# Eight cores of Trainium2, windowed attention with a strain-based weight and a feed-forward layer: two rounds of logits under one tanh and one combination, the causal mask added by a matrix product, and a new placement of all steps

## The chip, the cores and the metric

The kernel runs on the 8 cores of one Trainium2 chip. Each core works on one of the 8 sequences, with nothing exchanged between them. A time is the device time in microseconds (us) of the slowest core. The engines of a core are called PE (TensorE, matrix products), DVE (VectorE), ACT (ScalarE), POOL (GpSimd) and SP (SyncE, whose queue issues most transfers). Each runs its own instructions strictly in their order and waits on semaphores.

## The reference

One sequence has T = 512 tokens of C = 256 channels. The attention has 16 heads; a token looks at itself and the 63 before it (64 offsets). The weight of an offset comes from the difference of two 16-wide displacements.

```python
disp = (x @ W_disp.T)                 # 16 heads x 16
strain = disp_win - disp              # the 64 offsets of each token
fused = strain @ strain_fused_w.T + strain_fused_b      # 32: bond 16, damage 16
pos_feat = rel_pos_emb @ pos_proj_w.T
bond_logits = gelu(bond_feats + pos_feat) @ bond_out_w.T
damage = sigmoid(gelu(damage_feats) @ damage_out_w.T + damage_out_b)
logits = bond_logits - damage * 10.0
logits = where(cmask, logits, -inf)   # offsets ahead of the first token
weights = softmax(logits)             # over the 64 offsets
out = einsum(weights, val_win) @ c_proj_w.T
x = layernorm(x + out)
x = layernorm(x + ffn(x))             # W1, W2 rounded to -1, 0, 1; 1024 wide, GELU
```

## The kernel before

**Units, rounds and blocks.** The tokens are 4 blocks of 128. A unit is 4 of the 64 offsets for the 128 tokens of a block and all 16 heads, laid out as 128 rows (4 offsets x 32 features) by 2048 columns. So a block has 16 units, and there are 64. For each unit, DVE (heads 0 to 8) and POOL (heads 9 to 15) subtract the features of now from those of the past (`strain`) into a slot of `ring`, which has 7; ACT takes the GELU in place; PE multiplies by the output weights (`unit_logits`) into a PSUM bank `lg_ps`. A round is 4 units whose logits collect in one bank; a block has 4 rounds. Before the change two banks `lg_ps` take turns.

**From logits to weights.** DVE copies a round's bank to `lg_sb` (`logits_out`), PE transposes it into the bank `lt_ps` (`turn_logits`), ACT takes the tanh of the damage half (`damage_tanh`; the sigmoid is written as a tanh), DVE forms bond - 5 tanh into `E_` (`combine`). For block 0 POOL adds the mask (`mask_round`). With four rounds done, DVE takes the maximum over the offsets and subtracts it, ACT takes the exp, and the result goes to memory at a skew and comes back as a band of 128 positions (`skew`, `load_bands`, on SP's queue). PE transposes the band (`turn_band`), DVE copies it, and PE multiplies with the values (`weigh_values`). Then follow projection, layer norm, the feed-forward layer (`hidden`, ACT's `hidden_gelu`, `feed_out`) and the second norm.

**The features.** Block 0's past and now features are made in place. Those of blocks 1 to 3 go a longer way: `displacement(b)` and `features(b)` on PE, `features_out` on DVE, then SP's queue writes them to memory and reads them back shifted into `past` and `now`; blocks 0 and 1 in a first part, 2 and 3 in a second. Unit 16, the first of block 1, needs the first part. DVE also rounds w1 and w2 to -1, 0, 1 in eight pieces (`ternary`).

**What sets the order.** Every engine's program is one loop over steps. At a step each engine issues what tables of numbers (`TANH_AT`, `COMBINE_AT`, `FEAT_AT` and so on) list for it, and then its part of a unit: PE and ACT unit g, DVE and POOL unit g + 5 (`LEAD`). A number is relative to the end of a round or block, or is the step itself. `keep_warm` issues products into `lg_ps` whose results nobody reads.

## Time and profile before

| | |
|---|---|
| time, median of 3 runs | 203.34 us (203.09 to 203.65) |
| the profiled execution | 204.71 us |
| its span on the slowest core | 203.0 us (all cores: 198.5 to 203.0) |
| busy share of the span | PE 86%, DVE 76%, ACT 73%, POOL 68% |
| mean granted TensorE clock, slowest core | 0.924 of full speed |

The span is the time from a core's first to its last instruction. The units take the middle of it, from 11 to about 161 us; behind it are the softmax of block 3 and two feed-forward layers. A share is a mean over stretches that differ. The granted clock is 1.00 at 2.4 GHz and 0.50 at 1.2 GHz.

### The profile page before, as it was taken

How to read it: one execution, taken by the hardware profiler on the slowest of the kernel's cores; microseconds unless marked ns; L12 is line 12 of the kernel's file. 1: busy time of each engine (PE TensorE's matmuls, PEld its weight loads, DVE VectorE, ACT ScalarE, POOL GpSimd, SP SyncE). 2: the span in 40 equal slices, each digit the busy share in tenths (PEclk: the TensorE clock that was granted, in tenths of full speed). 3: DMA queues.
4: the chain of work that ended last, by engine and by line, in shares of the span. 5: the costliest groups of instructions: out<-in, count | busy, mean ns of one | idle time of the engine just before them, and what ended most of it. 6: DMA issues, size and time to landing. Idle time of an engine off the chain costs nothing.

```text
span 203.0 us, 3912 instructions; the slowest of 8 cores (198.5 to 203.0 us)
## 1 busy us (share of the span) xinstructions
PE 174.6 (86%) x1450; PEld 102.9 (51%) x1450; DVE 154.7 (76%) x213; ACT 148.8 (73%) x115; POOL 137.9 (68%) x97
## 2 busy tenths in 40 slices
PE   7739998939929918999789999998799999999991
PEld 6406553513413403244356655442394689998990
DVE  3399699699899999889999899989973497055202
ACT  2169999929989999979998999999999244400020
POOL 4699999289999999699999699949991001010101
PEclk9975799975995996799999999999999999999999
DMA  4999118929999273000000460000065001620000
GB/s 109 185 270 251 45 38 161 215 72 196 198 220 278 93 182 111 3 0 5 0 0 3 103 203 33 0 0 3 3 145 193 3 0 45 191 79 29 0 0 26
DMA packets 14787, 18.74 MB, mean 92 GB/s; under 512 B 1424, under 2 KB 11952, under 8 KB 14768
## 3 DMA queue, kind: packets, MB, share of 16 engines
q1 hardware_dynamic: 14336, 17.97, 36.4%
q10 hardware_dynamic: 432, 0.52, 0.9%
q8 instruction: 11, 0.18, 0.4%
...
## 4 chain that ended last, share of the span: by engine, by line
PE 51%; DVE 22%; issue 12%; DMA 7%; SPq 3%; DVEq 1%; POOL 1%; ACT 1%; POOLq 0%; ACTq 0%
PE lg_ps L842 19%; DVE ring L600 10%; PE sum_ps L981 4%; PE turn_ps L889 4%; PE sum_ps L906 3%; PE lt_ps L856 3%; DVE now_ps L650 3%; DMA now<-features 3%; PE lg_ps L990 3%; DMA pt_sb<-dispT 2%; DVE turn_ps L621 2%; PE sum_ps L968 2%; DMA features<-band 2%; PE turn_ps L968 2%; PE sum_ps L788 2%
## 5 line engine op out<-in xcount | busy, mean ns | idle before, releaser
L544 POOL TENSOR_TENSOR ring<-past,now 128x896 f32<-128x896 f32 (+7 forms) x64 | 125.4, 2001 | 8.6 <-DMA now<-features 4.6
L425 ACT ACTIVATE ring<-ring,posb 128x2048 f32<-128x2048 f32 (+7 forms) x64 | 117.5, 1893 | 3.3 <-POOL ring L544 3.0
L600 DVE TENSOR_TENSOR ring<-past,now_ps 128x1152 f32<-128x1152 f32 (+7 forms) x64 | 79.8, 1277 | 4.0 <-DMA now<-features 2.1
L842 PE MATMUL lg_ps<-ring,small 128*32 128x512 f32 (+14 forms) x512 | 69.7, 650 | 2.8 <-ACT ring L425 2.8
L554 POOL TENSOR_TENSOR rstd<-ve,minus_half 128x1 f32<-128x1 f32 x8 | 4.4, 551 | 49.0 <-DVE ve L703 49.0
L842 PEld LDWEIGHTS lg_ps<-ring,small 128*32 128x32 f32 x512 | 13.0, 117 | 26.5 <-issue 19.1
L856 PE MATMUL lt_ps<-ident,lg_sb 128*128 128x128 f32 x64 | 11.6, 310 | 8.4 <-DVE E_ L641 8.3
L856 PEld LDWEIGHTS lt_ps<-ident,lg_sb 128*128 128x128 f32 x64 | 7.6, 155 | 19.4 <-issue 18.8
L434 ACT ACTIVATE th<-lt_ps,half_bias 128x256 f32<-128x256 f32 x16 | 7.4, 463 | 11.8 <-PE lt_ps L856 11.7
L981 PE MATMUL sum_ps<-w,hT 128*128 128x256 f32 x64 | 14.9, 381 | 0.0
L449 ACT ACTIVATE hT<-sum_ps 128x512 f32<-128x512 f32 x4 | 2.4, 593 | 16.7 <-PE sum_ps L968 16.7
L699 DVE BATCH_NORM_STATS2 stats<-sum_ps 128x6 f32<-128x256 f32 x8 | 3.5, 431 | 13.1 <-PE sum_ps L981 11.7
L981 PEld LDWEIGHTS sum_ps<-w,hT 128*128 128x128 f32 x64 | 12.0, 190 | 2.4 <-ACT hT L449 0.8
L670 DVE COPY pt_sb<-turn_ps 128x512 f32<-128x512 f32 x12 | 8.3, 689 | 5.8 <-PE turn_ps L889 5.8
L592 DVE COPY lg_sb<-lg_ps 128x512 f32<-128x512 f32 x16 | 10.9, 684 | 0.5 <-PE lg_ps L842 0.5
L990 PE MATMUL lg_ps<-ident,ones 128*128 128x128 f32 x80 | 10.2, 276 | 0.0
L889 PEld LDWEIGHTS turn_ps<-ident,band 128*128 128x128 f32 x48 | 6.5, 196 | 6.8 <-issue 5.8
L990 PEld LDWEIGHTS lg_ps<-ident,ones 128*128 128x128 f32 x80 | 9.6, 192 | 0.1
L906 PEld LDWEIGHTS sum_ps<-V,pt_sb 128*64 128x64 f32 x192 | 6.4, 137 | 6.4 <-DVE pt_sb L670 4.2
L889 PE MATMUL turn_ps<-ident,band 128*128 128x128 f32 x48 | 8.8, 308 | 0.8 <-DVE w L623 0.7
L808 PE MATMUL now_ps<-shift,group_w 32*128 32x256 f32 x48 | 4.6, 397 | 5.3 <-DVE ring L600 5.3
L670 DVE COPY pt_sb<-now_ps 128x512 f32<-128x512 f32 x4 | 2.7, 689 | 7.6 <-PE now_ps L889 7.3
...
## 6 DMA issues: line engine op xcount, KB each, us to landing
...
now<-features SPq DMA_DIRECT2D x4, 224.0 KB, 11.8
```

What stands on the lines that cost most here:

```text
L425: nc.scalar.activation(v, v, ACT.Gelu, bias=posb[:, u:u + 1]).then_inc(gelu_done, 1)
L544: nc.gpsimd.tensor_tensor(to, before, at, ALU.subtract).then_inc(diff_pool, 1)
L592: nc.vector.tensor_copy(lg_sb[:, r % 2, :], lg_ps[r % 2][:]).then_inc(lg_evac, 1)
L600: nc.vector.tensor_tensor(to, before, at, ALU.subtract).then_inc(diff_dve, 1)
L670: nc.vector.tensor_copy(pt_sb[:, n % 2, :, :].rearrange("p h t -> p (h t)"), band_bank(b, n)).then_inc(pt_evac, 1)
L842: ins = nc.tensor.matmul(lg_ps[r % 2][32 * hg:32 * hg + 32, :].rearrange("p (h t) -> p h t", h=HPG)[:, :, lo:P], wlog[:, s, :], ring[:, g ...
L856: ins = nc.tensor.transpose(to[:, h // 2, h % 2, :, :, :], lg_sb[:, r % 2, h * P:(h + 1) * P], ident[:])
L889: ins = nc.tensor.transpose(band_bank(b, n)[:, h * P:(h + 1) * P], band[:, n // 2, :, n % 2 * HPG + h], ident[:])
L906: ins = nc.tensor.matmul(weigh_bank(b)[W * half:W * (half + 1), VW * head:VW * (head + 1)], pt_sb[:, n % 2, h, W * half:W * (half + 1)], V ...
L968: ins = nc.tensor.matmul(h, w1[:, c, f * P:(f + 1) * P], x1T[:, c, :], start=False, stop=(f % 4 == 3 and c == CC - 1))
L981: ins = nc.tensor.matmul(y, hT[:, f, :], w2[:, f, :], start=False, stop=(f == FC - 1))
L990: nc.tensor.matmul(lg_ps[0][:, 0:P], ones[:], ident[:], start=True, stop=True)
```

## The change

- Rounds 0 to 13 are taken two at a time. `lt_ps` becomes two banks; a half of the heads has one bank, and the two rounds of a pair lie side by side in each. One tanh and one combination of 512 columns serve both. Rounds 14 and 15 stay single.
- `lg_ps` becomes one bank instead of two. A round's first unit waits until DVE has copied the round before.
- The mask of block 0 is a product: ahead of each of its four rounds PE multiplies `mask` (16 rows) by `bond_row` into `lg_ps`, and the units add to it. POOL's four additions, and DVE's two memsets of the banks, are gone.
- A step is now a quarter of a unit (`BEAT`), and all tables are new. The ternary rounding is placed in eight pieces of one each instead of four of two.
- The last block's two band loads are split in four pieces of 32 rows each, which load 96 of the 128 positions.

```diff
+PAIRED = 14
+BEAT = 4
+def logit_rounds(k):
+
+    return range(2 * k, 2 * k + 2) if 2 * k < PAIRED else range(PAIRED // 2 + k, PAIRED // 2 + k + 1)
...
-        lg_ps = [ps("lg_ps0"), ps("lg_ps1")]
-        lt_ps = ps("lt_ps")
+        lg_ps = ps("lg_ps")
+        lt_ps = ctx.enter_context(nc.psum_tensor("lt_ps", [P, 2, 512], F32))
...
+        def band_pieces(b):
+
+            if b < TB - 1:
+                return ((slice(0, P), slice(0, BAND)),)
+            return [(slice(q * QUAD, (q + 1) * QUAD), slice(q % 2 * QUAD, q % 2 * QUAD + W + QUAD)) for q in range(P // QUAD)]
...
-            def damage_tanh(r):
-                act.wait_ge(lt_full, r + 1)
-                wait(act, logit_done, r - 1)
-                nc.scalar.activation(th[:, r % 2, :, :], logits_of(1), ACT.Tanh, bias=half_bias[:], scale=0.5).then_inc(tanh_done, 1)
+            def damage_tanh(k):
+                rounds = logit_rounds(k)
+                act.wait_ge(lt_full, rounds.stop)
+                wait(act, logit_done, rounds.start)
+                nc.scalar.activation(tanh_of(rounds), logits_of(rounds, 1), ACT.Tanh, bias=half_bias[:], scale=0.5).then_inc(tanh_done, 1)
...
-            def mask_round(q):
-                pool.wait_ge(logit_done, q + 1)
-                e = by_offset(0, slice(0, PARTS))[:, :, RW * q:RW * (q + 1), :]
-                off = mask[:, RW * q:RW * (q + 1)].unsqueeze(1).unsqueeze(3).to_broadcast([P, PARTS, RW, SLOTH])
-                nc.gpsimd.tensor_tensor(e, e, off, ALU.add).then_inc(masked, 1)
...
+                to = E_[:, b % 2, :, RW * SLOTH * q:RW * SLOTH * (q + len(rounds))]
+                nc.vector.scalar_tensor_tensor(out=to, in0=tanh_of(rounds), scalar=-5.0, in1=logits_of(rounds, 0),
+                                               op0=ALU.mult, op1=ALU.add).then_inc(logit_done, len(rounds))
...
+                if g % GRP == 0:
+
+                    wait(pe, lg_evac, r)
+                    if b == 0:
+                        nc.tensor.matmul(lg_ps[:].rearrange("p (h t) -> p h t", h=HPG), bond_row[:].rearrange("p g n -> p (g n)"),
+                                         mask[:, RW * r:RW * r + P].unsqueeze(1).to_broadcast([RW, HPG, P]), start=True, stop=False)
                 pe.wait_ge(gelu_done, g + 1)
-                if g % GRP == 0:
-
-                    wait(pe, lg_evac, r - 1)
...
-                wait(pe, logit_done, r)
+                wait(pe, logit_done, r - r % 2 if r < PAIRED else r)
```

**PE, the first units.** Before the change PE's program at the first units reads as follows. `ring` to `lg_ps` is a unit's logits (four products), `xp` to `sum_ps` the displacements of a block, `shift` with `diag_w` to `turn_ps` its features; the first of those, of 8 columns, is block 0's.

```order
L842 MATMUL lg_ps<-ring,small 32x4x80 x4
L842 MATMUL lg_ps<-ring,small 32x4x76 x4
L800 MATMUL turn_ps<-shift,diag_w 128x8 x2
L842 MATMUL lg_ps<-ring,small 32x4x72 x4
L788 MATMUL sum_ps<-xp,pt_sb 128x128 x4
L842 MATMUL lg_ps<-ring,small 32x4x68 x4
L800 MATMUL turn_ps<-shift,diag_w 128x256 x2
L788 MATMUL sum_ps<-xp,pt_sb 128x128 x4
```

After it, at the same place:

```order
L814 MATMUL turn_ps<-shift,diag_w 128x8 x2
L802 MATMUL sum_ps<-xp,pt_sb 128x128 x4
L855 MATMUL lg_ps<-mask,bond_row 128x512
L859 MATMUL lg_ps<-ring,small 32x4x80 x4
L859 MATMUL lg_ps<-ring,small 32x4x76 x4
L802 MATMUL sum_ps<-xp,pt_sb 128x128 x4
L859 MATMUL lg_ps<-ring,small 32x4x72 x4
L814 MATMUL turn_ps<-shift,diag_w 128x256 x2
L859 MATMUL lg_ps<-ring,small 32x4x68 x4
L802 MATMUL sum_ps<-xp,pt_sb 128x128 x4
L814 MATMUL turn_ps<-shift,diag_w 128x256 x4
```

Block 0's features and block 1's displacements have moved ahead of unit 0, block 1's features from behind unit 3 to behind unit 2, those of blocks 2 and 3 to behind unit 3.

**DVE, ahead of unit 16.** Before the change DVE does this from unit 13 to unit 17. `ring` is its part of a unit, `lg_sb` a copy of logits, `V` a copy of values, the pair to `turn_ps` and `w` a piece of ternary rounding.

```order
L600 TENSOR_TENSOR ring<-past,now_ps 128x9x124
L592 COPY lg_sb<-lg_ps 128x512
L600 TENSOR_TENSOR ring<-past,now_ps 128x9x120
L585 COPY band<-turn_ps 128x4x128
L600 TENSOR_TENSOR ring<-past,now_ps 128x9x116
L628 COPY V<-sum_ps 128x32x16
L621 TENSOR_SCALAR turn_ps<-w,tern 128x512
L623 SCALAR_TENSOR_TENSOR w<-w,tern,turn_ps 128x512
L621 TENSOR_SCALAR turn_ps<-w,tern 128x512
L623 SCALAR_TENSOR_TENSOR w<-w,tern,turn_ps 128x512
L600 TENSOR_TENSOR ring<-past,now_ps 128x1152 x2
L641 SCALAR_TENSOR_TENSOR E_<-th,lt_ps 128x2x128
```

After it, from unit 10 to unit 17:

```order
L641 TENSOR_SCALAR turn_ps<-w,tern 128x512
L643 SCALAR_TENSOR_TENSOR w<-w,tern,turn_ps 128x512
L621 TENSOR_TENSOR ring<-past,now_ps 128x9x100
L613 COPY lg_sb<-lg_ps 128x512
L621 TENSOR_TENSOR ring<-past,now_ps 128x1152
L621 TENSOR_TENSOR ring<-past,now_ps 128x9x124
L621 TENSOR_TENSOR ring<-past,now_ps 128x9x120
L621 TENSOR_TENSOR ring<-past,now_ps 128x9x116
L641 TENSOR_SCALAR turn_ps<-w,tern 128x512
L643 SCALAR_TENSOR_TENSOR w<-w,tern,turn_ps 128x512
L648 COPY V<-sum_ps 128x32x16
L621 TENSOR_TENSOR ring<-past,now_ps 128x1152 x2
```

The features are copied out further ahead, one piece of rounding is left directly ahead of unit 16 and two stand before unit 11 (one is shown), and the first combination is no longer behind unit 17.

**PE, the last units.** Before the change PE's program from unit 61 on reads as follows. `band` to `turn_ps` is a band transpose, `V,pt_sb` a value product, `lg_sb` to `lt_ps` the transposes of a round's logits, `ident,ones` the products of `keep_warm`.

```order
L842 MATMUL lg_ps<-ring,small 32x512 x4
L906 MATMUL sum_ps<-V,pt_sb 64x17 x8
L889 MATMUL turn_ps<-ident,band 128x128 x4
L842 MATMUL lg_ps<-ring,small 32x512 x4
L906 MATMUL sum_ps<-V,pt_sb 64x17 x8
L889 MATMUL turn_ps<-ident,band 128x128 x4
L856 MATMUL lt_ps<-ident,lg_sb 128x4x2x16 x4
L906 MATMUL sum_ps<-V,pt_sb 64x17 x16
L856 MATMUL lt_ps<-ident,lg_sb 128x4x2x16 x4
L990 MATMUL lg_ps<-ident,ones 128x128 x2
L917 MATMUL turn_ps<-ident,o_sb 128x128 x2
L924 MATMUL sum_ps<-xt,ident 128x256
```

After it, from unit 62 on:

```order
L859 MATMUL lg_ps<-ring,small 32x512 x4
L906 MATMUL turn_ps<-ident,band 128x128 x4
L923 MATMUL sum_ps<-V,pt_sb 64x17 x8
L859 MATMUL lg_ps<-ring,small 32x512 x4
L923 MATMUL sum_ps<-V,pt_sb 64x17 x8
L873 MATMUL lt_ps<-ident,lg_sb 128x4x2x16 x4
L1007 MATMUL lg_ps<-ident,ones 128x128 x4
L934 MATMUL turn_ps<-ident,o_sb 128x128 x2
L941 MATMUL sum_ps<-xt,ident 128x256
L1007 MATMUL lg_ps<-ident,ones 128x128 x2
L956 MATMUL sum_ps<-vp,oT_sb 128x256 x2
L873 MATMUL lt_ps<-ident,lg_sb 128x4x2x16 x4
```

Behind the last unit there were three rounds' transposes (two in the rows, one further on), one band transpose and three value products; now there are two rounds' transposes and one value product. Round 13 is turned between units 57 and 58, and the last band transpose and two value products have moved ahead of the last unit.

## Rows read from the trace of the kernel before

**Rows 1.** Busy us by stretch: PE, PEld, DVE, ACT, POOL, then PEclk, DMA, GB/s
```profile
13.00:22.00 9.00, 8.03 (x45) 3.97 (x46) 8.51 (x12) 8.89 (x11) 9.00 (x8) 0.50 0.81 243
24.00:41.00 17.00, 15.89 (x123) 8.30 (x122) 13.73 (x21) 17.00 (x12) 12.73 (x7) 1.00 0.67 134
41.00:57.00 16.00, 12.69 (x76) 5.00 (x76) 15.30 (x17) 11.01 (x9) 15.66 (x10) 0.79 0.82 156
57.00:79.00 22.00, 13.89 (x80) 4.74 (x80) 21.58 (x24) 21.94 (x15) 21.76 (x12) 0.80 0.74 194
79.00:95.00 16.00, 15.41 (x149) 6.52 (x150) 13.95 (x18) 14.88 (x9) 14.36 (x7) 0.84 0.01 2
95.00:151.00 56.00, 51.50 (x427) 27.59 (x428) 53.08 (x65) 54.21 (x40) 50.73 (x28) 1.00 0.16 42
```

**Rows 2.** Groups by line and form: busy us, mean ns of one, idle before
```profile
L544 POOL TENSOR_TENSOR ring<-past,now 128x896 f32<-128x896 f32 x49 | 101.7, 2116 | 8.4 <-DMA now<-features 4.6 <-PE lg_ps L842 3.8
L425 ACT ACTIVATE ring<-ring,posb 128x2048 f32<-128x2048 f32 x49 | 95.0, 1994 | 1.6 <-POOL ring L544 1.5
L434 ACT ACTIVATE th<-lt_ps,half_bias 128x256 f32<-128x256 f32 x16 | 7.4, 463 | 11.8 <-PE lt_ps L856 11.7
L641 DVE SCALAR_TENSOR_TENSOR E_<-th,lt_ps 128x256 f32<-128x256 f32 x16 | 6.6, 414 | 0.2 <-ACT th L434 0.2
L621 DVE TENSOR_SCALAR turn_ps<-w,tern 128x512 f32<-128x512 f32 x8 | 6.0, 750 | 0.1
L550 POOL TENSOR_TENSOR E_<-E_,mask 128x256 f32<-128x256 f32 x4 | 2.6, 642 | 0.0
```

**Rows 3.** Timeline of ACT: start us, us, operation, idle before it
```profile
45.17 0.47 ACT L434 ACTIVATE th<-lt_ps,half_bias 128x256 f32<-128x256 f32 x1 [3.79 <-PE lt_ps L856]
...
50.00 5.78 ACT L425 ACTIVATE ring<-ring,posb 128x2048 f32<-128x2048 f32 x3
...
150.59 7.67 ACT L425 ACTIVATE ring<-ring,posb 128x2048 f32<-128x2048 f32 x4
```

**Rows 4.** Timelines of DVE, SP's queue and POOL, up to unit 16
```profile
12.09 0.48 DVE L728 MEMSET lg_ps<- 128x512 f32 x1 [0.18 <-DVE posb L726]
...
23.22 0.69 DVE L585 COPY band<-turn_ps 128x512 f32<-128x512 f32 x1 [0.50 <-PE turn_ps L800]
...
23.94 1.77 SPq L388 DMA_DIRECT2D features<-band  x4
...
40.95 1.35 DVE L600 TENSOR_TENSOR ring<-past,now_ps 128x1152 f32<-128x1152 f32 x1 [2.14 <-DMA now<-features]
...
41.34 2.08 POOL L544 TENSOR_TENSOR ring<-past,now 128x896 f32<-128x896 f32 x1 [4.61 <-DMA now<-features]
```

**Rows 5.** Timeline of PE, first units, low clock and full clock
```profile
13.94 2.57 PE L842 MATMUL lg_ps<-ring,small 128*32 128x320 f32 x16 [2.76 <-ACT ring L425]
...
18.51 2.08 PE L788 MATMUL sum_ps<-xp,pt_sb 128*128 128x128 f32 x8
...
44.05 1.08 PE L856 MATMUL lt_ps<-ident,lg_sb 128*128 128x128 f32 x4 [3.28 <-DVE E_ L641]
...
61.80 5.31 PE L842 MATMUL lg_ps<-ring,small 128*32 128x512 f32 x24
...
135.76 2.78 PE L842 MATMUL lg_ps<-ring,small 128*32 128x512 f32 x24
```

**Rows 6.** Timelines of PE and ACT behind the last unit
```profile
159.97 1.07 PE L842 MATMUL lg_ps<-ring,small 128*32 128x512 f32 x8
...
165.57 0.63 PE L856 MATMUL lt_ps<-ident,lg_sb 128*128 128x128 f32 x4
...
169.79 0.63 ACT L440 ACTIVATE E_<-E_ 128x512 f32<-128x512 f32 x1 [1.78 <-DVE E_ L665]
...
171.82 0.39 PE L962 MATMUL sum_ps<-chunk_row,bias_parts 96*128 96x512 bf16 x1
```

**Rows 7.** The last band loads: SP's queue, PE, issue times, time to landing
```profile
174.03 1.61 SPq L376 DMA_DIRECT2D band<-band_scratch  x2
...
178.11 1.06 PE L889 MATMUL now_ps<-ident,band 128*128 128x128 f32 x8
...
L376 SPq DMA_DIRECT2D band<-band_scratch x8: 320/326/327, 72.5 to 175.3; - x8
...
DMA to landing us min/median/max: 2.1/4.9/5.4
```

220 lines of the change are left out of this document (110 added, 110 removed).

## The prediction, made before the changed kernel ran

> **What bounds the kernel now.** I read first the busy time by stretch [rows 1]. From 57 to 79 us ScalarE (ACT), VectorE (DVE) and GpSimd (POOL) are each busy for over 21.5 of 22 us; from 95 to 151 ACT is busy for 54.2 of 56, DVE for 53.1, TensorE (PE) for 51.5. No engine has much to give: removing work from one alone moves the end only until the next one binds. The reader should look for two other things: idle stretches that all engines share, and serial stretches. [rows 1] has one of the first kind: from 41 to 57 ACT is busy for only 11.0 of 16 us. The end, 164 to 203, is of the second kind.
>
> Then the groups by line [rows 2]. A unit costs POOL 2.12 us, ACT 1.99, DVE 1.35 [rows 4]; three ACT units issued back to back take 5.78 us and four 7.67, 1.92 each [rows 3]. A block of 16 units is therefore, on ACT, 16 x 1.92 = 30.7 plus tanh, exp and GELU. A sum for ACT is a sum for the middle of the kernel.
>
> Then the waits. ACT's longest in the middle is 3.79 us at 41.4, ahead of the second tanh, for PE's transposes [rows 3]. PE had waited 3.28 us for DVE's first combination [rows 5], and DVE and POOL had waited 2.14 and 4.61 us for the features that come back through memory [rows 4]. So the cause is the chain of features: block 1's were copied out at 23.22 to 23.91, the queue sent them at 23.94, and unit 16 began on POOL at 41.34 [rows 4].
>
> **The change, part by part.**
> *Features sooner.* PE now does the first feature product and block 1's displacements before unit 0, where it sat idle for 2.76 us [rows 5], and block 1's features right behind unit 2. Counted from PE's restart: before, 13.94 to the copy's start at 23.22, 9.3 us, which held four units, two feature products and one displacement. Now it can restart about 2 us sooner, loses one of those units and gains a displacement (2.08 at the low clock) and a mask product. A 512-column unit takes 2.78/3 = 0.93 us at the full clock and 5.31/3 = 1.77 at the low one [rows 5], and a mask product of 512 columns is bounded by the same two. At the low clock, as before (0.50 from 13 to 22 us [rows 1]), that is 9.3 + 2.1 + 1.8 - 1.1 = 12.1 us from 12.0, 0.9 later than before; at the full one about half of it, and the copy comes some 4 us sooner, as DVE allows. I take the middle, 1.6 sooner. ACT is busy without a gap from 24 to 41 [rows 1], and ended unit 15 at 45.17 - 3.79 = 41.4; less a tanh's 0.36, it can start unit 16 at 41.0 where it did at 45.5 (45.17 and a tanh): at most 4.5 us. DVE limits it. It was done with its work at 40.95 - 2.14 = 38.8 [rows 4]; the two memsets go (0.48 each, -1.0 [rows 4]), a third piece of ternary rounding (two instructions of 0.75 [rows 2], +1.5) is now ahead of unit 16, and it may wait up to 3 us for the second displacement at the low clock. Between no wait and 3 us I take 1.5, which lets unit 16 start 1.5 us later than ACT could: -3.0, bounds -4.5 and 0.
> *Pairs.* Nine tanh instead of 16 (0.46 us for 256 columns [rows 2], 0.36 from start to start). The trace has no 512-column tanh. From below it costs as one of 256 does, 0.46; from above as two, 0.93. I take 0.59, as the nearest fixed cost and twice the columns give, 0.49 start to start: six pairs in the loop, 2.9 instead of 12 x 0.36 = 4.3, -1.4. DVE's combination (0.41 [rows 2]) saves less, 0.1 a pair. ACT's saving is partly lost in waits for others: -1.0, bounds -1.4 and 0.
> *Mask on PE.* POOL loses four additions of 0.64 [rows 2], 2.6 us: nothing, POOL waited 4.61 for the features. PE gets four products, 0.93 to 1.77 each, 3.7 to 7.1 us. They stand in block 0, whose end PE spends waiting (3.28 before 44.05 [rows 5], and 57 to 79 it is busy for 13.9 of 22 [rows 1]): 0, bounds 0 and +1.5, which it costs if the ring of seven slots runs dry.
> *One bank for a round's logits.* PE can't start a round before DVE has copied the last one: 0.69 us for 512 columns [rows 4], plus DVE's turn. The order puts transposes, value or feed-forward products between nearly all rounds, so that the copy is hidden; between rounds 3 and 4 it is bare, and there PE has slack. If the cover were gone, 15 x 0.8 = 12 us. I take +0.5, bounds 0 and +5.
> *Softmax of block 0 later.* Its exp stands behind unit 27 and not unit 25, and PE's band transposes behind it: two units of 1.92, less what was gained ahead. +1.0, bounds 0 and +2.
> *The tail.* Before, three turns of transposes, tanh and combination follow each other through one bank, the last transposes at 165.57, 5.6 us behind the last unit's start at 159.97; PE started block 2's feed-forward at 171.82, 10.8 us behind the end of that unit (159.97 + 1.07) [rows 6]. Now round 13 is turned before unit 58, and two turns remain. I walk the new order from the unit's end: value product 0.6, transposes 0.6, tanh 0.5, combination 0.4 to 2.1; behind the projection and the last transposes 3.8 more to 5.9; tanh and combination 6.9; the maximum over the last round, both subtractions and the copy of the tokens, 2.8: 9.7 if ACT and DVE are not late, about 8.6 since DVE is then ahead of PE. -2.2. But one band transpose, two value products and one round's transposes, 2.4 us, now stand before the last unit. The waits of PE before it (95 to 151: 4.5 us idle [rows 1]) cover a part: +1.0. Together -1.2, bounds -4 and +1.5.
> *The last load in eight pieces.* The queue issued the two loads in 1.61 us, they landed in 2.1 to 5.4, and PE took the band up at 178.11 directly behind other work, without a wait [rows 7]. Eight issues of 0.33 [rows 7] and waits between them put the fourth piece about 1.3 us later, with a quarter of the bytes gone: 0, bounds -0.5 and +1.5. In the Trainium skill (DMA: Bandwidth & Descriptors) a transfer has a fixed cost of about 2 us, and many small ones should be made into one. The trace's shortest, 2.1 us, agrees; by that rule alone the pieces overlap their fixed costs and the sum stays.
>
> Sum: -3.0 - 1.0 + 0 + 0.5 + 1.0 - 1.2 + 0 = -3.7. The profiled execution took 204.71 us (its span is 203.0, 1.7 lie around it), 1.4 more than the median of the runs, 203.34, to which I apply the difference: 199.6 us.
>
> **Rivals.**
> *The head gives nothing* (chance 0.14): PE stays at the low clock, the features' copy starts at 24.1 instead of 23.2, and DVE with its extra rounding holds ACT. Then -0.7 of the sum remains: 202.6. For it: the low clock from 13 to 22 us, though the idle time ahead of it is now shorter. Against it: ACT's wait of 3.79 was for a combination that now stands far behind.
> *Everything fits* (0.12): ACT goes from unit 15 to 63 with few waits; -4.5, -1.4 and -3 in the tail: 194.4. Against it: DVE is loaded like ACT.
> *The single bank decides* (0.14, slower): each round costs PE the copy and DVE's delay before it is reached. PE is busy for 15.4 of 16 us from 79 to 95 [rows 1] and has nothing to spare. Without its own term the sum is -4.2, so that it decides from 4.2/11 = 0.38 us in each of the 11 rounds behind 41 us; at 0.55, 6.0 us, the time is 205.2. The Trainium skill (TensorE: Matmul & The Clock Gate, A second HAM failure mode) says that short PE waits at PSUM banks between groups of products can bring the clock down. The trace has no drop from 95 to 151, though 4.5 us of waits lie there [rows 1]. At the low clock each unit would cost 0.84 us more [rows 5], so that one drop of four units costs 3.4 and puts the time near 203.0.
> *The later exp decides* (0.08): block 0's exp comes two whole units later, 3.8 us instead of my 1.0, and PE waits for its bands, with the ring full behind it: -0.9, 202.4; with a head of -2 instead of -3, 203.4, no change. Against it: DVE has done more of its rounding by then.
>
> The forecast has the rest, 0.52, with a range of its own from 197.5 to 201.8. The bound for "no change" is 0.3%, 0.6 us, about what a measurement of this kernel can tell. Below 196.2 or above 204.0 I leave 2 in 10. Faster: the forecast, everything fits, and most of the first rival, 0.74; the same, from the first and the last rival, 0.09; slower, the single bank and half of the last, 0.17.
>
> **What would show it.** Block 1's features copied out before 22.5 us and unit 16 on ACT before 43.5 instead of 45.5; ACT's idle time between 41 and 57 under 3 us; a 512-column tanh at 0.59; the mask products of 0.9 to 1.8 us; PE's idle time ahead of a round's first unit under 0.3 us in the mean; the exp of the last softmax under 9.0 us behind the start of the last unit's products on PE (before 169.79 - 159.97 = 9.8 [rows 6]); no wait for the last bands. Wrong would be: the clock at its low level for longer than before, PE waiting for the copies of the logits in blocks 2 and 3, or the eight pieces landing behind PE's feed-forward products.

## The result: slower, and the profile after

The changed kernel took 208.35 us (median of 4 executions, 207.62 to 213.26) beside 203.50 of the kernel before on the same chip (203.09 to 204.10). The ratio is 1.022, with a 95% interval from 1.018 to 1.027: 2.2% slower, where 1.8% faster was forecast, and outside the range of 196.2 to 204.0. Medians are over all executions, while ratios leave out those in which one die was disturbed and those over 1.5% above the fastest of the same kernel (the 213.26 is one, through a single core that took 211.4 us).

The time is that of the slowest core, so I read the cores first. The view lists each core's span and mean granted TensorE clock.

```profile
core 0: 201.9 us, clock 0.954
core 1: 205.9 us, clock 0.971
core 2: 203.4 us, clock 0.945
...
```

Two things are to be seen. The mean clock is not lower than before (over the executions' eight cores 0.961, 0.942 before), so the loss is no loss of mean clock. And the slowest core stands 4 us above the median one. Over the executions that the ratios count (those of before beside the first experiments) the median core went from 200.2 to 201.9, and the slowest from 202.0 to 205.9: less than half of the loss is common to all cores, the rest is a wider spread.

Core 1, the slowest of this profile, is late from its first unit on. ACT's first three units, first on core 1, then on core 5:

```profile
15.05 3.74 ACT L452 ACTIVATE ring<-ring,posb 128x1280 f32<-128x1280 f32 x3 [1.51 <-POOL ring L573]
```
```profile
12.27 3.73 ACT L452 ACTIVATE ring<-ring,posb 128x1280 f32<-128x1280 f32 x3 [1.51 <-POOL ring L573]
```

On the seven other cores unit 0 begins at 11.6 to 13.1 us. One such late core (15.1 to 15.9 us) is also in the traces of runs 9, 13 and 15 below; run 13 has the head of the kernel before, so this lateness is not the change's alone. Core 1's rows show a granted clock of 1.00 up to 41 us, although its products up to 23 us take as long as those at 0.50 in [rows 5] (2.05 us for eight displacement products, 2.08 there); its mean of 0.971 is probably too high.

Busy time by stretch on the slowest core (core 5 before, core 1 now), columns as in [rows 1]:

```profile
24.00:41.00 17.00, 14.77 (x102) 7.46 (x98) 15.66 (x24) 14.70 (x13) 13.59 (x9) 1.00 0.74 135
41.00:57.00 16.00, 10.88 (x74) 4.62 (x78) 15.14 (x18) 14.76 (x9) 14.29 (x8) 0.89 0.82 155
...
95.00:151.00 56.00, 52.09 (x419) 28.50 (x420) 49.13 (x58) 50.38 (x34) 48.83 (x26) 0.97 0.14 38
```

From 41 to 57 us ACT is busy for 14.8 us where [rows 1] had 11.0: the hole that the change aimed at is closed. But it opened elsewhere. From 24 to 41 ACT is busy for 14.7 of 17 us (17.0 before), from 95 to 151 for 50.4 (54.2 before), where POOL and DVE are less busy too (48.8 and 49.1, before 50.7 and 53.1). The waits say for whom (engine, what it waited with, for whom; us in total, times, longest):

```profile
POOL ring L573 <- PE lg_ps L859: 13.2, 8, 4.5
...
ACT th L462 <- PE lt_ps L873: 6.4, 3, 3.2
...
PE lg_ps L859 <- DVE lg_sb L613: 6.0, 2, 3.8
...
ACT ring L452 <- DVE ring L621: 5.7, 9, 1.2
```

POOL waited 3.8 us for PE's freed ring slots before [rows 2] and waits 13.2 now. ACT's wait for transposes shrank (11.7 to 6.4, most of the rest behind the last unit), and in its place ACT waits nine times for a unit from DVE. PE has a new wait of its own for the copies of the logits. ACT's timeline has the first of its waits for DVE, ahead of units 10 and 11:

```profile
34.32 1.69 ACT L452 ACTIVATE ring<-ring,posb 128x1664 f32<-128x1664 f32 x1 [1.22 <-DVE ring L621]
36.77 1.63 ACT L452 ACTIVATE ring<-ring,posb 128x1600 f32<-128x1600 f32 x1 [0.76 <-DVE ring L621]
```

Ahead of units 10 to 12 ACT waits so on seven of the eight cores, 1.9 us in the mean of all (4.5 and 3.7 on cores 2 and 7); in the kernel before it waits there on none. PE's timeline shows both of the new things on it, the mask products and the bare copies:

```profile
15.46 2.05 PE L802 MATMUL sum_ps<-xp,pt_sb 128*128 128x128 f32 x8
17.44 2.07 PE L855 MATMUL lg_ps<-mask,bond_row 16*128 16x512 f32 x2
19.44 2.31 PE L859 MATMUL lg_ps<-ring,small 128*32 128x320 f32 x16
...
48.45 1.12 PE L855 MATMUL lg_ps<-mask,bond_row 16*128 16x512 f32 x2
49.50 3.48 PE L859 MATMUL lg_ps<-ring,small 128*32 128x512 f32 x32
56.79 5.34 PE L859 MATMUL lg_ps<-ring,small 128*32 128x512 f32 x32 [3.81 <-DVE lg_sb L613]
...
65.94 1.93 PE L859 MATMUL lg_ps<-ring,small 128*32 128x512 f32 x16 [2.15 <-DVE lg_sb L613]
```

and DVE's timeline why the first of these copies came late:

```profile
50.80 3.88 DVE L621 TENSOR_TENSOR ring<-past,now_ps 128x1152 f32<-128x1152 f32 x3 [0.76 <-PE lg_ps L859]
54.61 0.75 DVE L641 TENSOR_SCALAR turn_ps<-w,tern 128x512 f32<-128x512 f32 x1
55.39 0.75 DVE L643 SCALAR_TENSOR_TENSOR w<-w,tern,turn_ps 128x512 f32<-128x512 f32 x1
56.05 0.68 DVE L613 COPY lg_sb<-lg_ps 128x512 f32<-128x512 f32 x1
```

PE had ended the round at 49.50 + 3.48 = 52.98. The copy stood behind three units of the ring and a piece of ternary rounding, and began at 56.05. With two banks PE could have gone on into the other one, since ACT had unit 16 ready. All eight cores have these two waits, 3.8 to 4.0 us ahead of unit 16 and 1.7 to 2.2 ahead of unit 20, four have 0.5 us ahead of unit 12, and none has one in blocks 2 and 3. Behind the first of them the granted clock is low on every core, for 3.4 us (6.8 on core 2); on core 1 (columns as in [rows 1]):

```profile
57.40:60.80 3.40, 3.40 (x24) 0.87 (x16) 3.37 (x4) 3.40 (x3) 3.40 (x2) 0.50 1.12 229
```

The kernel before has two such stretches on each core between 54 and 84 us, so that its clock is the lower one there (0.80 from 57 to 79 us and 0.84 from 79 to 95 in [rows 1], 0.92 and 1.00 now on core 1).

The table puts the whole course in one view: the start of a unit on ACT, the median over the eight cores of each profiled run, in us. "To the end" is from unit 63's start to the start of the last normalisation, as a difference of the two medians. The last two columns are experiments that follow.

```
                  before  changed  head only  no mask
unit 12             33.5     35.3       33.5     33.8
unit 16             44.1     42.6       43.5     41.1
unit 24             60.8     61.0       59.6     58.1
unit 40             96.5     97.9       95.0     96.2
unit 48            117.9    119.2      117.0    117.3
unit 60            147.5    151.0      146.3    148.5
unit 63            153.2    156.6      152.0    154.2
to the end          44.4     42.6       44.5     42.8
```

The changed kernel is 1.5 us ahead at unit 16, has lost that by unit 24, is 3.4 behind at unit 63, and wins 1.8 back in the tail. Behind the last unit (164.77 here, 159.97 in [rows 6]) the exp comes 8.7 us later than the start of that unit's products (9.8 before) and block 2's feed-forward 9.7 (11.85 before):

```profile
164.77 1.07 PE L859 MATMUL lg_ps<-ring,small 128*32 128x512 f32 x8
...
174.45 0.39 PE L979 MATMUL sum_ps<-chunk_row,bias_parts 96*128 96x512 bf16 x1
...
180.74 1.09 PE L906 MATMUL now_ps<-ident,band 128*128 128x128 f32 x8
```
```profile
173.49 0.63 ACT L468 ACTIVATE E_<-E_ 128x512 f32<-128x512 f32 x1 [1.38 <-DVE E_ L683]
```
```profile
176.99 3.61 SPq L402 DMA_DIRECT2D band<-band_scratch  x8
```

### The profile page after: what moved, and what is told of

The parts are those of the page before. It is cut to its first block, busy times and chain, and to the rows that moved or that the text cites. A ratio compares the mean times of both kernels' runs of the same rounds, so it can differ in the third digit from the quotient of the medians.

```text
span 205.9 us, 3913 instructions; the slowest of 8 cores (200.5 to 205.9 us)
## 1 busy us (share of the span) xinstructions
PE 178.4 (87%) x1458; PEld 106.5 (52%) x1458; DVE 153.1 (74%) x204; ACT 148.5 (72%) x108; POOL 136.3 (66%) x94
## 4 chain that ended last, share of the span: by engine, by line
PE 51%; DVE 21%; issue 14%; DMA 10%; ACT 1%; DVEq 1%; SPq 0%; POOLq 0%; POOL 0%; ACTq 0%
PE lg_ps L859 15%; DVE ring L621 10%; DMA band<-band_scratch 4%; PE turn_ps L906 4%; DMA band_scratch<-E_ 3%; PE sum_ps L998 3%; PE sum_ps L802 3%; PE lg_ps L1007 3%; PE sum_ps L923 3%; PE now_ps L822 2%; DMA pt_sb<-dispT 2%; DVE now_ps L668 2%; PE sum_ps L985 2%; PE turn_ps L985 2%; PE lt_ps L873 2%
## 5 line engine op out<-in xcount | busy, mean ns | idle before, releaser
L573 POOL TENSOR_TENSOR ring<-past,now 128x896 f32<-128x896 f32 (+7 forms) x64 | 125.6, 1997 | 16.2 <-PE lg_ps L859 13.2
L859 PE MATMUL lg_ps<-ring,small 128*32 128x512 f32 (+14 forms) x512 | 64.5, 612 | 6.0 <-DVE lg_sb L613 6.0
L859 PEld LDWEIGHTS lg_ps<-ring,small 128*32 128x32 f32 x512 | 13.2, 114 | 32.5 <-issue 18.5
L717 DVE BATCH_NORM_STATS2 stats<-sum_ps 128x6 f32<-128x256 f32 x8 | 3.4, 429 | 11.8 <-PE sum_ps L998 10.6
L873 PEld LDWEIGHTS lt_ps<-ident,lg_sb 128*128 128x128 f32 x64 | 7.1, 141 | 7.9 <-issue 6.3
L873 PE MATMUL lt_ps<-ident,lg_sb 128*128 128x128 f32 x64 | 9.8, 280 | 1.4 <-DVE lg_sb L613 0.8
L462 ACT ACTIVATE th<-lt_ps,half_bias 128x512 f32<-128x512 f32 (+1 forms) x9 | 5.6, 626 | 6.4 <-PE lt_ps L873 6.4
L891 PE MATMUL sum_ps<-vp,xp 128*128 128x256 f32 x32 | 8.5, 412 | 1.9 <-DVE V L648 1.9
L891 PEld LDWEIGHTS sum_ps<-vp,xp 128*128 128x128 f32 x32 | 6.2, 204 | 6.4 <-DVE V L648 3.8
## 6 DMA issues: line engine op xcount, KB each, us to landing
band_scratch<-E_ SPq DMA_DIRECT2D x4, 512.0 KB, 11.8
now<-features SPq DMA_DIRECT2D x4, 224.0 KB, 11.7
```

The lines of the kernel that those rows point to most:

```text
L573: nc.gpsimd.tensor_tensor(to, before, at, ALU.subtract).then_inc(diff_pool, 1)
L859: ins = nc.tensor.matmul(lg_ps[32 * hg:32 * hg + 32, :].rearrange("p (h t) -> p h t", h=HPG)[:, :, lo:P], wlog[:, s, :], ring[:, g % SLOTS ...
L873: ins = nc.tensor.transpose(to[:, h // 2, h % 2, :, :, :], lg_sb[:, r % 2, h * P:(h + 1) * P], ident[:])
L891: ins = nc.tensor.matmul(sum_ps[:, i * C:(i + 1) * C], xp[:, c, W * kb:W * kb + P], wv[:, c, :], start=(c == 0), stop=(c == CC - 1))
```

## The experiments

All times are medians; each ratio is against the kernel before on the same chip, with its 95% interval. To use the changed kernel's quarter steps in the kernel before, its tables were multiplied by four, which leaves its order as it was.

**1. One bank, on the kernel before.**
```
-                nc.vector.tensor_copy(lg_sb[:, r % 2, :], lg_ps[r % 2][:]).then_inc(lg_evac, 1)
+                nc.vector.tensor_copy(lg_sb[:, r % 2, :], lg_ps[0][:]).then_inc(lg_evac, 1)
...
-                    wait(pe, lg_evac, r - 1)
+                    wait(pe, lg_evac, r)
...
+OUT_AT = (0, -5, 4, 2, 4, -4, 0, 0, -1, -4, 1, 0, -4, -7, 20, 76)
```


> The kernel before, with one PSUM bank for the logits of all rounds, and the copies of the logits placed where the changed kernel has them (except that of the last round, which stays where it was; the idle products at the end wait for it). Nothing else is changed. If the single bank is the cause (theory B: PE cannot begin a round before DVE has copied the last one, and the ring runs dry behind it), this kernel is slower by most of what the change cost, +3 to +5 us, and PE's waits for the copies sum to over 5 us. If it is not (theory A: the new places of DVE's and PE's work in the middle are the cause), it is within 1 us of 203.5.

226.5 us, ratio 1.112 (1.108 to 1.117): far more than either theory said. On the slowest core:

```profile
ACT th L436 <- PE lt_ps L858: 20.2, 6, 8.4
DVE lg_sb L594 <- PE lg_ps L844: 17.8, 6, 9.9
PE lg_ps L844 <- DVE lg_sb L594: 16.5, 9, 5.4
```

DVE waits for PE to end a round (17.8 us), and PE for DVE to copy it (16.5).

**2. The changed operations at the old places.** All tables are those of the kernel before, times four, a pair standing where its second round stood; the copies stand as in run 1.
```
+TANH_AT = (28, 16, 44, 40, 28, 24, 140, 132, 120)
+COMBINE_AT = (28, 16, 40, 32, 28, 20, 96, 100, 112)
+TERN_AT = (44, 44, 80, 80, 92, 92, 108, 108)
...
```


> The changed kernel's operations (one bank, mask on PE, nine tanh and nine combinations, last bands in eight pieces) with all steps at the places of the kernel before, except the copies of the logits. Theory A (the places are the cause): 201 to 203.5, since the operations themselves save some ACT time. Theory B (the single bank, the mask and the wait for pairs are the cause): 207 to 209, as the changed kernel.

231.8 us, 1.139 (1.134 to 1.143). Theory A falls: for these operations the new places are a gain, of 23 us. At the old places it is the operations, with the early copies, that cost, as theory B had it, though B's number was far too small there. Whether single ones of the new places cost something is not shown by this.

**3. The head alone, on the kernel before.**
```
+DISP_AT = (0, 6, 13)
+DISP_OUT_AT = (0, 5, 15)
+FEAT_AT = (0, 11, 14, 14)
+FEAT_OUT_AT = (2, 11, 15, 18)
+ABS_AT = (11, 12, 18, 18)
+TOTAL_AT = (16,)
+TOTAL_OUT_AT = (18,)
```


> The kernel before with only the features' head placed as in the changed kernel: displacements, feature products, their copies, the weights' sizes and their total, in quarter steps. Both theories take the gain of the head as real (unit 16 on ACT about 1.5 us sooner): 201.5 to 202.5 if nothing takes it back; 203.5 if ACT loses it again to DVE in the units 8 to 12, where the changed kernel waits 1.9 us in the mean of the cores.

203.17 us, 0.998 (0.995 to 1.001), no change that can be measured, though the sign is that of the table above: 1.2 us sooner at unit 24 and at unit 63. In the time 0.7 or so is left of it, an amount that the interval does not tell from none.

**4. The ternary pieces at their old places, in the changed kernel.**
```
-TERN_AT = (19, 23, 41, 52, 65, 68, 81, 108)
+TERN_AT = (44, 44, 80, 80, 92, 92, 108, 108)
```


> The changed kernel with the eight ternary pieces at the places of the kernel before (44, 80, 92, 108, in pairs). Theory A, with the ternary pieces as the part of the places that makes DVE late: 206 to 207, one to two us less than the changed kernel's 208.3, and ACT's waits ahead of units 10 to 12 and 18 to 19 go from 2.5 us in all to under 1. Theory B: no change, 208.

214.0 us, 1.051 (1.047 to 1.055): wrong for both theories. Spread out and early the pieces are better placed than in pairs later, where DVE is 3.2 us late for unit 28. The wait ahead of units 10 to 12 stayed (some 2 us in the mean, all ahead of unit 12), so the rounding had not caused it; without the cost of the mask (run 9) it is gone.

**5 and 6. Is it the bank, or the place of the copies?** Run 5 is run 1 with its two banks kept, so that only the copies' places differ from the kernel before. Run 6 is run 1 (one bank) with every copy directly behind its round:
```
-OUT_AT = (0, -5, 4, 2, 4, -4, 0, 0, -1, -4, 1, 0, -4, -7, 20, 76)
+OUT_AT = (0, 0, 0, 0, 0, 0, 0, 0, 0, 0, 0, 0, -4, 0, 20, 76)
```


> The control of the first one-bank kernel: the kernel before with its two banks for the logits, and only the copies of the logits at the places that the changed kernel has (the last round's stays). If the early places of the copies cost, because VectorE waits in order for TensorE to end the round, this is near the 226.5 us of the one-bank kernel. If the bank itself costs (TensorE waits before a round, with the ring full behind it), this is under 206.

> The kernel before with one bank and each copy directly behind its round's last unit (never ahead of it, at most one step late), the last three as before where the order allows. If one bank can be had cheaply with mild places: 205 to 210. If the cost is in the bank, or in the in-order queue of VectorE wherever the copy stands, 215 to 227.

Run 5: 210.8 us, 1.037 (1.032 to 1.042). Run 6: 220.7 us, 1.084 (1.076 to 1.092). So at the old places the early copies cost 7.5 us by themselves and the single bank 15.3 more ((1.112 - 1.037) x 203.3); milder places leave it at +17 in all. Among the longest waits of run 5's slowest core there is none of PE for the copies; DVE's is there:

```profile
DVE lg_sb L594 <- PE lg_ps L844: 11.4, 6, 3.6
```

**7. No mask products** (the causal mask is left out, so block 0's values differ).
```
-                    if b == 0:
-                        nc.tensor.matmul(lg_ps[:].rearrange("p (h t) -> p h t", h=HPG), bond_row[:].rearrange("p g n -> p (g n)"),
-                                         mask[:, RW * r:RW * r + P].unsqueeze(1).to_broadcast([RW, HPG, P]), start=True, stop=False)
...
-                        start=(g % GRP == 0 and b > 0), stop=(g % GRP == GRP - 1))
+                        start=(g % GRP == 0), stop=(g % GRP == GRP - 1))
```


> The changed kernel without the four mask products on TensorE (the causal mask is left out, so the output differs; all else as it is). My theory: they cost where TensorE is behind, in the first rounds at the low clock (2.0 us at 17.5) and before units 4, 8 and 12; without them ACT's waits at units 10 to 12 (1.9 us in the mean) shrink, and the time goes from 208.3 to 206.5 to 207.5. If the mask is free as I predicted, 208.

Ratio 1.0055 (1.001 to 1.010), where the changed kernel has 1.022: 0.017 x 203.3 = 3.4 us for four products, by the two intervals 2.1 to 4.7. The ratio rests on four of ten executions, since most of the others stood over 1.5% above the fastest; the median of all ten is 205.70 us, 1.013 of the kernel before, and by the medians of all executions the products cost 2.2. They last 1.12 to 2.07 us, some 5.4 in all, so a good part of it reaches the end. The table shows the place: 1.5 us at unit 16, 2.9 at unit 24, 2.4 at unit 63. So do two other readings of the traces: block 1's features are copied out from 18.7 to 19.9 us (20.2 to 25.3 with the products), and ACT's waits for DVE ahead of units 10 to 12 are gone on all cores.

**8. The pairs split in two**, the tanh as shown, the combination likewise.
```
-                nc.scalar.activation(tanh_of(rounds), logits_of(rounds, 1), ACT.Tanh, bias=half_bias[:], scale=0.5).then_inc(tanh_done, 1)
+                for r in rounds:
+                    one = range(r, r + 1)
+                    nc.scalar.activation(th_of(r), logits_of(one, 1), ACT.Tanh, bias=half_bias[:], scale=0.5).then_inc(tanh_done, 1)
```


> The changed kernel with each pair's tanh and combination split in two of 256 columns, back to back at the pair's place. Prices the shared instruction alone: seven tanh more of about 0.36 us from start to start instead of 0.57 a pair is 7 x 0.15 = 1.0 us more on ACT, and about 0.1 a pair on VectorE: 209 to 210. If sharing saves nothing in the middle, because ACT waits anyway, 208.3.

208.9 us, 1.015 (1.006 to 1.023, from two of four executions), an interval that overlaps the changed kernel's. Its ACT reaches unit 63 at 156.6, as the changed kernel's does. Sharing the instruction is worth nothing that can be measured here, though the interval is nearly 2 us wide to either side. A 512-column tanh takes 0.67 us, not 0.59:

```profile
L462 ACT ACTIVATE th<-lt_ps,half_bias 128x512 f32<-128x512 f32 x7 | 4.7, 669 | 0.4 <-PE lt_ps L873 0.4
```
```profile
L465 ACT ACTIVATE th<-lt_ps,half_bias 128x256 f32<-128x256 f32 x16 | 6.7, 461 | 6.6 <-PE lt_ps L878 6.6
```

**9. The mask in bf16.**
```
-        mask = sb("mask", RW, P + W - RW)
-        bond_row = sb("bond_row", RW, HG, QUAD)
+        mask = sb("mask", RW, P + W - RW, dtype=BF16)
+        bond_row = sb("bond_row", RW, HG, QUAD, dtype=BF16)
```


> The changed kernel with the mask and its one-hot rows in bf16 (the value that masks is rounded, to the same effect), so that each mask product is one pass instead of four. The run without the mask stood 3.4 us under the changed kernel. If it is the time of the product (1.05 to 2.0 us, bare ahead of a round's first unit) that costs, a product of some 0.4 us (a bf16 one of 96x512 takes 0.39 in the trace) gives most of it back: 205.5 to 206.5. If it costs because of what it waits for, or because the masked columns make the unit's work different, there is no gain: 208.3.

204.9 us, 1.010 (1.004 to 1.017, from two of six executions). The products' durations in ns (min/median/max), first of the changed kernel, then of this one:

```profile
L855 PE MATMUL lg_ps<-mask,bond_row x8: 587/692/1217, 17.4 to 49.0; 16*128 16x512 f32 x8
```
```profile
L855 PE MATMUL lg_ps<-mask,bond_row x4: 385/385/602, 13.7 to 43.5; 16*128 16x512 bf16 x4
```

Two instructions of 0.59 or more became one of 0.39, and 0.012 x 203.3 = 2.5 us came back with them (by the intervals 0.9 to 4.1; by the medians of all executions some 3). Since only the product's length was changed, it was its time on PE, not what it waits for. ACT's waits for DVE ahead of units 10 to 12 are at most 0.2 us here. POOL's wait for PE on core 4 went from 11.8 to 6.4 us (8.3 in run 7), first the changed kernel's row, then this one's:

```profile
POOL ring L573 <- PE lg_ps L859: 11.8, 10, 4.5
```
```profile
POOL ring L573 <- PE lg_ps L859: 6.4, 8, 2.3
```

**10 and 11. Two banks in the changed kernel, without and with the bf16 mask.** PSUM then has one bank left for the transposes, so the rounds go singly again, each one's combination ahead of the next one's transposes.
```
-        lg_ps = ps("lg_ps")
-        lt_ps = ctx.enter_context(nc.psum_tensor("lt_ps", [P, 2, 512], F32))
+        lg_ps = [ps("lg_ps0"), ps("lg_ps1")]
+        lt_ps = ps("lt_ps")
...
-PAIRED = 14
+PAIRED = 0
+TURN_AT = (7, 8, 12, 16, 11, 16, 14, 16, 22, 16, 16, 15, 4, 7, 17, 18)
+TANH_AT = (12, 14, 18, 28, 20, 26, 20, 30, 28, 22, 20, 24, 10, 40, 28, 26)
```


> The changed kernel with two banks for the logits again and one for the transposes, hence 16 single tanh and combinations, each placed between its round's transposes and the next ones; mask products in fp32 and all other places as changed. It differs from the unpaired run (208.9, of which the sharing is nothing) by the bank. If the one bank costs what is left in the middle, 204 to 206; if the places of the changed kernel already hide it, 208 to 209; if the extra waits between turns cost more than the bank gave, over 210.

> The same with the mask in bf16: the candidate to beat both. If the two costs add up, 3 us for the mask and 3 for the bank, 201 to 203; if both act through the same wait (the ring that runs dry behind TensorE), one of them alone gives all, 203 to 206.

223.6 us, 1.096 (1.089 to 1.102), and 219.1 us, 1.078 (1.074 to 1.082). The last case came about, for a reason that is mine: ACT waits in its order for transposes that I had placed too close ahead of each tanh.

```profile
ACT th L461 <- PE lt_ps L872: 30.8, 10, 5.2
POOL ring L572 <- PE lg_ps L858: 26.5, 15, 6.1
```

They say nothing of the bank. They suggest what the second bank of transposes is for: with it the wait between one round's combination and the next one's transposes goes; run 8 keeps that, and loses nothing by its single tanh. No run shows it by itself.

**12. The last band in two pieces.**
```
-            if b < TB - 1:
-                return ((slice(0, P), slice(0, BAND)),)
-            return [(slice(q * QUAD, (q + 1) * QUAD), slice(q % 2 * QUAD, q % 2 * QUAD + W + QUAD)) for q in range(P // QUAD)]
+            return ((slice(0, P), slice(0, BAND)),)
```


> The changed kernel with the last block's band loaded in two pieces as before, not in eight. On a core that ends early TensorE waited 0.45 us for the first pieces, on the slowest not at all. If the eight issues cost (1.6 us on the queue), 207.3 to 208; if the smaller transfers help, 208.5 to 209.5; if neither, as I predicted, 208.3.

208.0 us, 1.021 (1.016 to 1.026), beside 1.022: no difference that can be measured, as predicted.

**13. The mask products on the kernel before**, two banks, old places, GpSimd's additions removed.
```
+                    if b == 0:
+                        nc.tensor.matmul(lg_ps[r % 2][:].rearrange("p (h t) -> p h t", h=HPG), bond_row[:].rearrange("p g n -> p (g n)"),
+                                         mask[:, RW * r:RW * r + P].unsqueeze(1).to_broadcast([RW, HPG, P]), start=True, stop=False)
                 pe.wait_ge(gelu_done, g + 1)
```


> The kernel before with its two banks and places, and only the mask as fp32 products on TensorE, issued ahead of the wait for the unit's GELU. If the products cost because they stand behind the copy of a single bank (copy, product, unit, one after the other), here they run while TensorE would wait for a GELU: 203 to 204. If TensorE has no room for them in block 0 at all, 205 to 207.

204.98 us, 1.010 (1.007 to 1.013): 2.0 us for the products where nothing stands in front of them. So they cost on both kernels; whether more in the changed one (3.4) the intervals leave open. The first one, at the low clock, holds back unit 0's products, which start at 15.21 us instead of 13.94 [rows 5]:

```profile
13.31 1.97 PE L833 MATMUL lg_ps<-mask,bond_row 16*128 16x512 f32 x2 [1.99 <-DVE lg_ps L722]
15.21 2.31 PE L837 MATMUL lg_ps<-ring,small 128*32 128x320 f32 x16
```

**14. Head, and blocks 2 and 3 behind their logits, at the changed places, on the kernel before.** In every table columns 2 and 3 are the changed kernel's, 0 and 1 those of the kernel before, times four; rounds 12 to 15 stand as changed, and block 1's feed-forward products stand 4 to 14 quarter steps earlier than before, its last normalisation 20, which the order needs.
```
+MAX_AT = (24, 32, 13, 29)
+EXP_AT = (36, 48, 32, 34)
+BAND_AT = ((44, 52, 41, 42), (56, 56, 47, 42), (60, 64, 51, 46), (68, 68, 57, 49))
...
```


> The kernel before, two banks, mask on GpSimd, 16 single tanh, with the changed kernel's head and with its places of blocks 2 and 3 behind their logits (band, values, projection, feed-forward, early maximum, round 13 turned early, last rounds). If the head (-0.4) and the tail (-2) of the changed kernel can be had without its middle, 200.5 to 201.5, faster than both. If the places of the tail need the one bank's rhythm, ACT or DVE get late before unit 63 and it is 203 to 206.

208.7 us, 1.029 (1.026 to 1.032). At unit 52 it is 1.6 us ahead of the kernel before (124.2, 125.8), then ACT waits 2.1 to 3.0 us for round 12's transposes, and 7.0 behind the last unit, since with one bank of transposes round 14 must wait for round 13's combination, which stood behind the copies of the bands.

**15. The exps of blocks 0 and 1 one unit later**, with the bf16 mask; the band copies and value products move as the bands do, block 1's attention by 2 to 4.
```
-EXP_AT = (45, 37, 32, 34)
+EXP_AT = (49, 41, 32, 34)
-BAND_AT = ((45, 38, 41, 42), (45, 43, 47, 42), (49, 45, 51, 46), (62, 50, 57, 49))
+BAND_AT = ((49, 42, 41, 42), (49, 47, 47, 42), (53, 49, 51, 46), (62, 54, 57, 49))
...
```


> The changed kernel with the bf16 mask (204.9), and the exp of blocks 0 and 1 one unit later, where ScalarE waits 0.9 and 1.1 us for the subtraction, with the bands' steps behind it 4 quarter steps later. If those waits are really lost time of the bounding engine, 203 to 204; if the later bands make TensorE late by as much, 205 or more.

214.6 us, 1.056 (1.053 to 1.059), 9.4 us behind run 9 by the ratios. The two waits of 1 us were cheap; moving them made ACT wait for DVE at units 28 (4.2 us in the mean of the cores), 36 to 38 (4.1) and 42 (2.3), DVE being held by band copies whose products PE had not reached:

```profile
ACT ring L452 <- DVE ring L621: 13.4, 8, 4.6
DVE pt_sb L688 <- PE turn_ps L906: 12.1, 9, 3.8
```

**16. Head, and only the last rounds turned sooner, on the kernel before.** The last values of each table are rounds 12 to 15.
```
-OUT_AT = (4, 4, 8, 8, 0, 12, 8, 12, 16, 12, 4, 0, -4, 40, 64, 76)
-TURN_AT = (4, 20, 12, 16, 0, 20, 28, 24, 24, 20, 16, 12, 20, 48, 52, 56)
+OUT_AT = (4, 4, 8, 8, 0, 12, 8, 12, 16, 12, 4, 0, -4, 16, 25, 46)
+TURN_AT = (4, 20, 12, 16, 0, 20, 28, 24, 24, 20, 16, 12, 20, 23, 17, 22)
...
-EARLY_MAX_AT = (356,)
+EARLY_MAX_AT = (300,)
```


> The kernel before with the changed head, and of the tail only the last rounds: tanh 12 behind unit 60, round 13 turned between units 61 and 62, round 14 directly behind unit 63, so that one round instead of three is left to turn one after the other; the early maximum stands where VectorE waits for a band, and the last maximum behind block 2's normalisation. If TensorE's order behind the last unit sets the end (it has no idle time there from 147 to 163), the exp of the last softmax comes 1 to 2 us sooner and the time is 201 to 202; if the feed-forward of block 2 sets it whatever the exp does, 202.5 to 203.2.

208.7 us, 1.026 (1.022 to 1.029). I had put the early maximum and a copy of logits ahead of the last band copy, and PE stood still for 2.2 us behind them, where it had not waited before. The stretch of 7 us below at a clock of 0.55 costs at most 0.45 x 7 = 3.2 us more, an estimate. PE's timeline, and the stretches around it (columns as in [rows 1]):

```profile
164.25 1.11 PE L858 MATMUL lt_ps<-ident,lg_sb 128*128 128x128 f32 x4 [2.16 <-DVE lg_sb L594]
```
```profile
147.00:163.00 16.00, 14.72 (x137) 9.18 (x135) 8.04 (x15) 10.34 (x9) 3.22 (x3) 1.00 0.30 88
163.00:170.00 7.00, 5.75 (x32) 4.73 (x33) 3.22 (x7) 1.76 (x2) 0.00 (x0) 0.55 0.00 0
170.00:180.00 10.00, 9.93 (x82) 9.52 (x81) 3.73 (x9) 3.60 (x5) 0.55 (x1) 0.97 0.26 74
```

The granted clock is 1.00 up to 163 us and 0.55 in the next 7 (near 1.2 instead of 2.4 GHz). The Trainium skill (TensorE: Matmul & The Clock Gate, section "A second HAM failure mode") tells of a kernel in which frequent short idle times of PE between groups of products, as it goes through its PSUM banks, make the clock go to and fro. This stretch is akin to it, but a single wait of 2.16 us, for a copy that DVE makes, came before a single fall. In the changed kernel too each core's wait of 3.8 to 4.0 us at the one bank is followed by a stretch at 0.50, and yet its mean clock is the higher one.

**17 and 18. Head, and the normalisation of block 2 ahead of the last subtraction, on the kernel before.** Run 17 puts the copy of the tokens between the halves of the subtraction (steps 412 and 444), run 18 behind both (412 and 412).
```
-                    for parts in head_parts(b):
+                    for parts in head_parts(b) if b < TB - 1 else ():
                         less_maximum(b, parts)
+                for n in listed(step, LAST_SUB_AT):
+                    less_maximum(TB - 1, slice(n, n + 1))
...
+LAST_SUB_AT = (412, 444)
```


> The kernel before with the changed head (203.17, 0.2% faster), and in the tail on VectorE: last maximum, block 2's normalisation, first half of the subtraction, copy of the transposed tokens, second half (it was: maximum, both halves, normalisation, copy). The copy ends some 0.8 us sooner, the first exp starts 0.4 later. If the feed-forward products set the end (TensorE has no idle time from 170 to 183 there): 202.4 to 202.8. If the exp does (its band is just in time): 203.2 to 203.6.

> The same with both halves of the subtraction ahead of the copy of the tokens: normalisation 0.7 us sooner, the copy only 0.2 sooner, both exps 0.4 to 0.5 later. It has nearly nothing of the feed-forward's gain and all of the exp's loss: 203.2 if the exp has slack, 203.6 if it has none.

203.18 us, ratio 0.9966 (0.9935 to 0.9998), and 203.17 us, 0.9960 (0.9929 to 0.9990). They don't differ from each other, nor measurably from run 3. Run 17's DVE shows why the earlier normalisation bought nothing:

```profile
166.76 0.54 DVE L710 TENSOR_SCALAR xt<-sum_ps,mv,rstd 128x256 f32<-128x256 f32 x1
167.22 0.68 DVE L668 TENSOR_TENSOR E_<-E_,now_ps 128x512 f32<-128x512 f32 x1
169.14 0.42 DVE L715 COPY x1T<-turn_ps 128x256 f32<-128x256 f32 x1 [1.24 <-PE turn_ps L952]
```

and run 18's PE:

```profile
165.19 4.18 PE L995 MATMUL lg_ps<-ident,ones 128*128 128x128 f32 x36
169.21 0.38 PE L952 MATMUL turn_ps<-ident,xt 128*128 128x128 f32 x2
```

PE's products whose results nobody reads (4.18 us of them) stand ahead of the transposes of the tokens, and end when they end. Their number would have to be cut with the move; that wasn't tried. The kernel before has the same 4.18 us of them in the same place. These two are the best versions of the study: some 0.3 to 0.4% faster than the kernel before, by intervals that just leave out 1, and 2.6% faster than the changed kernel.

## Why the prediction was wrong, by its steps

- **The mask: predicted 0, measured +3.4.** This step failed. I had named the cover, "block 0, whose end PE spends waiting", and given it a ceiling of +1.5 from the ring running dry. But block 0's end isn't where the products are: they stand ahead of units 0, 4, 8 and 12, and there PE has the displacements and features to make, for which DVE waits in its order, and whose way back sets unit 16. The first product also lies at the low clock on seven cores (2.0 to 2.07 us, the other three mostly 1.12). So a product is longer than both bounds that I took from a unit's logits (0.93 and 1.77). Taken out (run 7) or made cheap (run 9) they give 3.4 and 2.5 us back, with intervals of some 1.3 and 1.6 us to either side; alone on the kernel before they cost 2.0 (run 13).
- **One bank: predicted +0.5, bounds 0 and +5.** This step failed too, in its reasoning. I counted on PE's order to hide the copy, and where it is bare, between rounds 3 and 4, on slack of PE. Just there, ahead of unit 16, PE waited 3.8 to 4.0 us for it on every core, and 1.7 to 2.2 ahead of unit 20. PE's order hides it when DVE comes at once; but DVE is in order as well, with up to seven units, rounding and bands in its queue. The copy before could stand up to four units late; with one bank it can't, and either DVE waits for the round to end or PE for the copy. At the old places that costs 7.5 for the copies and 15.3 for the bank (runs 1 and 5), more than the 12 that I gave as the cost without cover. At the changed places it has no measured price of its own, as runs 10 and 11 failed to isolate it. Without the mask the changed kernel is 1.0 us behind at unit 63 (154.2, 153.2); the head is worth -1.2 there, so the middle with its one bank costs about 2.2 on the median core. This is worked out, not measured alone. The table gives the place of most of it: from unit 16 to unit 40, where both waits of PE lie, ACT takes 55.3 us, and 55.1 without the mask, beside 52.4 before. The later exp and the new places of all steps lie in that stretch as well, and a part of the 1.5 us gained ahead of it is lost again there; how much of the difference is the bank's stays open.
- **Features sooner: predicted -3.0.** Direction right, size not. The copy comes 1.4 us sooner in the median (starting at 20.2 to 22.9 on seven cores where it was 22.5 to 24.0; 25.3 on the slowest), and 3.8 sooner without the mask products ahead of it (run 7). Unit 16 is 1.5 us sooner in the median (slowest core 45.9, no gain). Alone the head is worth 1.2 us to the median core at unit 63 and some 0.7 at most in the time (run 3). With DVE 1.35 and POOL 2.1 us a unit, both as loaded as ACT, units 12 to 24 cannot use the rest.
- **Pairs: predicted -1.0.** Nothing measurable (run 8). The 512-column tanh was undersized (0.67 for 0.59), and ACT spends the rest waiting.
- **Softmax of block 0 later: predicted +1.0.** Not isolated. Run 15, which moves it once more, shows that such a move can cost far more than the move itself.
- **Tail: predicted -1.2.** 44.4 to 42.6 us, -1.8. The walk through its order gave 8.6 us from the end of the last unit to block 2's feed-forward, and the trace has 8.6 (174.45 - 165.84); the exp was forecast under 9.0 behind the unit's start and came at 8.7. This step was right, its size on the mild side.
- **The last band in eight pieces: predicted 0.** Right (run 12), and PE took up the band at 180.74 without a wait.

The rival "the single bank decides" had the direction, and at 205.2 was 3 us short, without the mask's part. Its mechanism, a cost in each of the eleven rounds behind 41 us, did not happen: PE waited ahead of two rounds only. Its second branch, one drop of the clock behind a wait at the bank, did happen on every core, but where the kernel before had such drops as well. None of the three signs that I had named for being wrong appeared: the clock is not low for longer, PE's waits for the copies lie in block 1 and not in blocks 2 and 3, and the eight pieces came in time. The sum failed in block 0 and at the start of block 1, where I had named no sign.

Missing altogether was the spread: I reckoned with one core's timeline, and a variant can be faster on the median core (run 9: 198.9 in the median and 202.9 on the slowest; before 200.2 and 201.4) and still be slower. What widens it is seen in part. Core 1 had its late start, some 2.4 us of its 4. Then the low-clock stretches fall on other units from core to core. On cores 2 and 7 one begins near 28 us, and there ACT waits 4.5 and 3.7 us for DVE ahead of units 10 to 12, elsewhere 0 to 2.2; runs 8 and 12, with the same mask products, have three and two such cores, runs 7 and 9 none. That part of the spread comes with the mask in fp32. On the slowest core three low-clock stretches hit parts in which PE was awaited, of the kind of this one behind a wait for block 1's band, ahead of a 4.46 us wait of POOL:

```profile
118.43 0.89 PE L906 MATMUL turn_ps<-ident,band 128*128 128x128 f32 x4 [1.88 <-DMA band<-band_scratch]
119.25 2.08 PE L822 MATMUL now_ps<-shift,group_w 32*128 32x256 f32 x12
```

From 95 to 151 us four cores, core 1 among them, have such a stretch (0.97 in the mean of that part), where the kernel before had 1.00 on all. No experiment took the spread apart, and how its parts add up stays open.
